# Two feed-forward layers rebuilt: weights stationary, activations come out transposed, gates read back broadcast

### What does this kernel compute?

```python
x = x + tanh(g_xattn[0]) * gated_convolution(ctx, layernorm(x))      # 16 heads, 256 taps
x = x + tanh(g_ffn[0])   * ffn0(layernorm(x))
x = x + tanh(g_xattn[1]) * wkv(time_decay, time_first, layernorm(x), ctx)   # a scan over tokens
x = x + tanh(g_ffn[1])   * ffn1(layernorm(x))

# ffn0: 64 routed experts of width 32, top 6 by sigmoid score, at most 128 tokens each,
#       and a shared expert of width 64
scores = sigmoid(x @ w_gate)                    # the 6 best, divided by their sum
h = silu(x @ w_up_gate[e]) * (x @ w_up_value[e])
y = sum_e gate[token, e] * (h @ w_down[e])  +  shared(x)

# ffn1: 8 experts of width 176, top 2 by softmax, and a shared expert of width 352
```

### What was edited?

The feed-forward layers go over pairs of batches (`TB = 2`, 256 tokens). A stationary block of 128 x 128 weights meets 256 transposed tokens, moving. A group is 256 hidden features: two blocks of gate columns and two of value columns, 24 matmuls of 256 columns. The features come out on partitions, as the down product needs them, and `turn_h` is gone. Layer 0 takes nine groups a pair (the first is the shared expert), layer 1 seven, against twice six and twice five chunks. Since the gate now differs along the free axis and is shared by the partitions of an expert, the gates of a pair are turned (`gT`), copied (`gates_copied`), written to DRAM, and read back broadcast over partitions, four transfers a group in layer 0, into one of three buffers `G`. GpSimd multiplies `av` with `G` in place, and takes over the low part of the activations from VectorE (`low`). Up products run six groups ahead of the down products. Routing handles two batches in one instruction where it can. The scan of a pair runs two steps behind. Layer 1's weights arrive in eleven transfers, most of them over layer 0's. All loops are unrolled.

```diff
-KT = 3
-CP = KT * P
-LAG = 3
+TB = 2
+TOK = TB * R
+UPB = NT * 2 * P
+UPG = 2 * UPB
+NG0, NG1 = 1 + E0 * H0 // TOK, 7
+LAG = 6
+AVR = LAG + 1
+GR = 3
...
+            def gates(q):
+                n, g = place(q)
+                i = weighed(q) - 1
+                if i >= GR:
+                    sp.wait_ge(hw_ok, i - GR + 1)
+                for j, row, rows, expert in gate_rows(n, g):
+                    if j is None:
+                        src = bass.AP(gate_d.tensor, (n * E0 + expert) * TOK, [[0, rows], [4 * TOK, 2], [1, TOK]])
+                        sp.dma_start(G[row:row + rows, i % GR], src).then_inc(G_in[i % GR], 16)
...
+            def gates_out(n):
+                sp.wait_ge(gts_ok, n + 1)
+                experts = E0 if n < NPAIR else E1
+                sp.dma_start(gate_d[n * E0:n * E0 + experts, :], gts[0:experts, :]).then_inc(gate_out, 16)
...
-            def weigh(q, par, weights, experts, width):
-                pool.wait_ge(av_ok, q + 1)
-                if not (isinstance(q, int) and q < 2):
-                    pool.wait_ge(hT_ps, q - 1)
-                pool.tensor_tensor(hw[:, par, 0:width].rearrange("p (e h) -> p e h", e=experts),
...
+                pool.wait_ge(G_in[i % GR], 16 * landed(i))
+                pool.wait_ge(av_ok, q + 1)
+                pool.tensor_tensor(av[:, q % AVR, j:2], av[:, q % AVR, j:2], G[:, i % GR, j:2], ALU.mult)\
                     .then_inc(hw_ok, 1)
...
+            def low(q):
+                pool.wait_ge(hT_hi_ok, q + 1)
...
+                    pool.tensor_tensor(hT_lo[:, q % 2], av[:, q % AVR], hT_hi[:, q % 2].bitcast(F32),
+                                       ALU.subtract).then_inc(hT_lo_ok, 1)
...
+            def high(q):
+                if first_weighed(*place(q)) < 2:
+                    act.wait_ge(hw_ok, weighed(q))
...
+                    act.activation(hT_hi[:, q % 2].rearrange("p j k -> p (j k)"),
+                                   av[:, q % AVR].rearrange("p j k -> p (j k)"), ACT.Copy).then_inc(hT_hi_ok, 1)
...
+            def gT(n):
+                experts = E0 if n < NPAIR else E1
+                pe.wait_ge(g_ok, n + 1)
...
+                for i in range(TB):
+                    mm = turn(GT[0:experts, i * P:(i + 1) * P], g_tok[:, i, 0:experts])
+                mm.then_inc(gT_ps, 1)
...
-                        mm = pe.matmul(U[upar][:, half, 0:width], xp[:, xpar, t, :], w(low, t, a, a + width),
+                        mm = pe.matmul(dst, w[:, col + t * step:col + t * step + P], xp[:, n % 2, t, :],
                                        start=(i == 0), stop=(i == len(parts) - 1))
...
-            def turn_h(q, par, width):
-                pe.wait_ge(hw_ok, q + 1)
-                if not (isinstance(q, int) and q < 2):
-                    pe.wait_ge(hT_lo_ok, q - 1)
-                for k in range(tiles(width)):
-                    mm = turn(HT[par][:, k * P:(k + 1) * P], hw[:, par, k * P:(k + 1) * P])
-                mm.then_inc(hT_ps, 1)
...
+            for q in range(QN + LAG):
+                m, g = place(min(q, QN - 1))
+                if q < QN:
+                    p, s = m - 2, g - late(m)
+                    up(q)
...
+                if q >= LAG:
+                    down(q - LAG)
```

More of the change, by code:

```diff
@@ L24 @@
 LN_EPS = 1e-5
-KT = 3
-CP = KT * P
-E0, H0, TOP0, CAP0, HS0 = 64, 32, 6, 128, 64
[L34 to L39, removed]
-E1, H1, TOP1, HS1 = 8, 176, 2, 352
[L44 to L54, removed]
+Y0 = 4
@@ L58 @@
[L58 to L66, removed]
-LAG = 3
[L68 to L75, removed]
+LOW_EARLY = 9
+L0 = 4
+EARLY1 = 3
@@ new lines, with place, first_weighed, weighed @@
+WA = EARLY1 * UPG
+LATE_UP = SH0
+LATE_DOWN = SH0 + (NG1 - EARLY1) * UPG
+W1 = NG1 * (UPG + 2 * C)
+SHARED1 = 3
+WK = 12
+def place(q):
+    n = max(m for m in range(STEPS) if QS[m] <= q)
+    return n, q - QS[n]
+def first_weighed(n, g):
+    if n < NPAIR:
+        return 2 if g == 0 else 0
+    return (2, 1)[g] if g < 2 else 0
+def weighed(q):
+    return sum(first_weighed(*place(k)) < 2 for k in range(q + 1))
+def gate_rows(n, g):
+    if n < NPAIR:
+        return [(None, k * H0, H0, 8 * (g - 1) + k) for k in range(P // H0)]
+    pieces = []
+    for j in range(first_weighed(n, g), 2):
+        at = (2 * g + j - SHARED1) * P
+        end = at + P
+        row = 0
+        while at < end:
+            n_rows = min(end, (at // H1 + 1) * H1) - at
+            pieces.append((j, row, n_rows, at // H1))
+            row, at = row + n_rows, at + n_rows
+    return pieces
@@ L78, with landed @@
+GATED = [q for q in range(QN) if first_weighed(*place(q)) < 2]
+PIECES = [len(gate_rows(*place(q))) for q in GATED]
+def landed(i):
+    return sum(PIECES[k] for k in range(i % GR, i + 1, GR))
+SPLIT_AT = {(1, 1): 0, (1, 3): 1, (1, 7): 2, (2, 1): 3, (2, 3): 4, (2, 7): 5,
+            (3, 3): 6, (3, 4): 7, (3, 5): 8, (3, 6): 9, (3, 7): 10, (3, 8): 11,
+            (4, 0): 12, (4, 1): 13, (4, 2): 14, (4, 3): 15, (4, 4): 16, (4, 5): 17, (4, 6): 18,
+            (5, 0): 19, (5, 1): 20}
 S_GATE, S_TD, S_FS = 0, 4, 4 + NT
@@ L153, in build @@
[L153 to L165, removed]
@@ L305, in _ @@
                 sp.dma_start(w1_raw[:, part], w1[:, part]).then_inc(w1_in[i], 16)
[L306 to L315, removed]
+            values(0)
@@ new lines, in _ @@
+            values(1)
+            gates_out(0)
+            for n in range(STEPS):
+                sp.wait_ge(gate_out, 16 * (n + 1))
+                if n == NPAIR:
+                    late_weights(6)
+                for g in range(1, QS[n + 1] - QS[n]):
+                    gates(QS[n] + g)
+                    if n == NPAIR - 1 and g > 3:
+                        late_weights(g - 4)
+                    if n in (NPAIR - 1, NPAIR) and g == 3:
+                        values(n - 1)
+                if n == NPAIR - 1:
+                    late_weights(5)
+                if n == NPAIR:
+                    late_weights(7)
+                if n > NPAIR:
+                    for i in range(TB):
+                        result(n - NPAIR - 1, i, n - NPAIR)
+                if n < STEPS - 1:
+                    gates_out(n + 1)
@@ L316, in _ @@
+            for i in range(TB):
+                result(NPAIR - 1, i, NPAIR + i)
             sp.wait_ge(out_done, 16 * B)
@@ L359, in _ @@
                         z_of(0, hg + 1, h, z0_pool)
[L360 to L362 removed]
+                    if h == 0:
+                        low0(hg)
+            for m in range(NHG - 1, LOW_EARLY):
                 low0(m)
@@ L487, in _, with weigh @@
-            step1(0, 0, True, False)
-            with pool.Fori(0, (B - 2) // 2) as i:
-                for k in range(2):
-                    step1(2 * i + (k + 1), 1 - k, False, False)
-            step1(B - 1, 1, False, True)
+            def weigh(q):
+                j = first_weighed(*place(q))
+                if j == 2:
+                    return
+                i = weighed(q) - 1
+                pool.wait_ge(G_in[i % GR], 16 * landed(i))
+                pool.wait_ge(av_ok, q + 1)
+                pool.tensor_tensor(av[:, q % AVR, j:2], av[:, q % AVR, j:2], G[:, i % GR, j:2], ALU.mult)\
+                    .then_inc(hw_ok, 1)
@@ new lines, in low1 @@
+            def low1(u):
+                pool.wait_ge(s1_hi, u + 1)
+                raw, hi, lo = split_at(u)
+                pool.tensor_tensor(lo, raw, hi.bitcast(F32), ALU.subtract).then_inc(s1_lo, 1)
+            rstd(0)
+            pool.wait_ge(xn_ok, TB)
+            low0(LOW_EARLY)
+            xT_low(0)
+            for m in range(LOW_EARLY + 1, NP0 - 1):
+                low0(m)
+            rstd(1)
+            low0(NP0 - 1)
+            xT_low(1)
+            for q in range(QN + LAG - 1):
+                m, g = place(min(q, QN - 1))
+                if q >= LAG - 1:
+                    low(q - (LAG - 1))
+                if q >= QN:
+                    continue
+                p = m - 2
+                last = QS[m + 1] - QS[m] - 1
+                if 0 < m < STEPS - 1 and g == 0:
+                    rstd(m + 1)
+                if 0 <= p < NPAIR and g == last:
+                    divided(p)
+                weigh(q)
+                if 0 < m < STEPS - 1 and g == 1:
+                    xT_low(m + 1)
+                if 0 <= p < NPAIR and g == 3:
+                    with_values(p)
+                if 0 < m <= NPAIR and g == 6:
+                    rstd2(m - 1)
+                if (m, g) in SPLIT_AT:
+                    low1(SPLIT_AT[m, g])
@@ L614, in _ @@
-            step1(0, 0, True, False)
-            with act.Fori(0, (B - 2) // 2) as i:
-                for k in range(2):
-                    step1(2 * i + (k + 1), 1 - k, False, False)
-            step1(B - 1, 1, False, True)
+                if q > 1:
+                    act.wait_ge(av_ok, q - 1)
+                if q < QS[NPAIR] and q % NG0 == 0:
```

(162 more changed lines are left out.)

987 lines of the change are left out of this document (391 added, 596 removed).

### What did one profiled run look like?

The page is one execution under the profiler, slowest core; times in us unless marked ns, Lnnn a source line. Parts: engine busy times, 40 slices in busy tenths (PEclk is TensorE's granted clock), DMA queues, the critical chain, the costliest instruction groups (busy, mean ns, idle before and its releaser), DMA issues.

```text
span 391.0 us, 7732 instructions
## 1 busy us (share of the span) xinstructions
PE 363.2 (93%) x2320; PEld 328.5 (84%) x2320; DVE 265.4 (68%) x703; ACT 165.4 (42%) x361; POOL 203.2 (52%) x263
## 2 busy tenths in 40 slices
PE   0699996999999999999999999998899999999997
PEld 0444435998998999899999999897899999999996
DVE  4599997565687787869788786868445545444543
ACT  1275001263552737263462727454245262634522
POOL 2599996586626454553636444884323223241321
PEclk9999995899999999999999999999899999999999
DMA  5994100910000000000000031000000000000000
GB/s 166 338 422 151 38 0 14 418 47 3 0 2 1 2 0 0 0 0 0 0 0 0 0 125 66 1 2 0 15 1 15 1 13 13 0 13 0 13 14 14
DMA packets 6852, 18.66 MB, mean 48 GB/s; under 512 B 528, under 2 KB 4784, under 8 KB 6192
## 3 DMA queue, kind: packets, MB, share of 16 engines
q1 hardware_dynamic: 6832, 18.41, 13.0%
HBM read 17.34 MB, written 1.07 MB: 47 GB/s over the span
## 4 chain that ended last, share of the span: by engine, by line
PE 58%; DVE 14%; issue 10%; ACT 9%; POOL 4%; DMA 3%; DVEq 1%; POOLq 0%; ACTq 0%
PE U L709 27%; PE DN L732 12%; PE HT L624 5%; PE U L651 4%; PE U L655 4%; PE U L653 4%; ACT L537 2%; DVE sb_ L1045 2%; POOL hw L382 2%; PE M L624 2%; DVE mask L954 2%; DMA taps_with_d<-padded 2%; DVE av L1011 1%; ACT hT_hi L544 1%; POOL w_lo L417 1%
## 5 line engine op out<-in xcount | busy, mean ns | idle before, releaser
L382 POOL TENSOR_TENSOR hw<-av,g 128x384 f32<-128x384 f32 (+2 forms) x88 | 69.8, 794 | 124.4 <-DVE av L1011 53.9
L537 ACT ACTIVATE sil<-U 128x384 f32<-128x384 f32 (+2 forms) x88 | 41.0, 466 | 165.8 <-PE U L709 129.2
L1011 DVE TENSOR_TENSOR av<-sil,U 128x384 f32<-128x384 f32 (+2 forms) x88 | 45.6, 518 | 51.6 <-ACT sil L537 34.1
L732 PE MATMUL DN<-w_hi,hT_hi 128*128 128x256 f32 x248 | 69.9, 310 | 0.5 <-POOL w_lo L417 0.5
L732 PE MATMUL DN<-w_lo,hT_hi 128*128 128x256 f32 x248 | 62.6, 281 | 0.0
L1016 DVE TENSOR_TENSOR hT_lo<-HT,hT_hi 128x384 fp32r<-128x384 f32 (+1 forms) x88 | 46.4, 527 | 12.2 <-ACT hT_hi L544 11.9
L709 PE MATMUL U<-w_hi,xT_hi 128*128 128x384 f32 (+1 forms) x192 | 50.0, 342 | 0.0
L709 PE MATMUL U<-w_lo,xT_hi 128*128 128x384 f32 (+1 forms) x192 | 48.1, 332 | 0.0
L732 PEld LDWEIGHTS DN<-w_hi,hT_hi 128*128 128x128 f32 x248 | 46.8, 189 | 0.8 <-POOL w_lo L417 0.8
L732 PEld LDWEIGHTS DN<-w_lo,hT_hi 128*128 128x128 f32 x248 | 47.1, 190 | 0.0
L732 PE MATMUL DN<-w_hi,hT_lo 128*128 128x256 f32 x248 | 44.5, 284 | 2.2 <-DVE hT_lo L1016 2.2
(11 more groups left out here) (125 smaller groups left out, 644.0 us busy)
## 6 DMA issues: line engine op xcount, KB each, us to landing
w_raw<-in_w SPq DMA_DIRECT2D x4, 1600.0 KB, 15.0
w_raw<-in_w SPq DMA_DIRECT2D x4, 880.0 KB, 9.0
tz<-taps_with_d SPq DMA_DIRECT2D x4, 512.0 KB, 5.2
w_raw<-in_w SPq DMA_DIRECT2D x4, 384.0 KB, 4.6
xs<-in_x SPq DMA_DIRECT2D x2, 512.0 KB, 5.1
cr<-in_ctx_rev SPq DMA_DIRECT2D x2, 512.0 KB, 5.6
ct<-in_ctx_t SPq DMA_DIRECT2D x1, 1024.0 KB, 6.5
out_x<-xs SPq DMA_DIRECT2D x8, 128.0 KB, 1.7
```

The costliest lines, as they stand in the source:

```text
L382: pool.tensor_tensor(hw[:, par, 0:width].rearrange("p (e h) -> p e h", e=experts), av[:, 0:width].rearrange("p (e h) -> p e h", e=experts) ...
L537: act.activation(sil[:, 0:width], U[par][:, 0, 0:width], ACT.Silu).then_inc(sil_ok, 1)
L732: mm = pe.matmul(DN[:, 0:C], h[:, par, k * P:(k + 1) * P], w(low, c * KT + k), start=(c == 0 and i == 0), stop=(c == chunks - 1 and i == l ...
L1011: dve.tensor_tensor(av[:, 0:width], sil[:, 0:width], U[par][:, 1, 0:width], ALU.mult).then_inc(av_ok, 1)
```

### How long did it take before?

| | before |
|---|---|
| median of 3 runs | 392.48 us |
| the profiled execution: its time, its span | 392.75 us, 391.0 us |
| TensorE (PE) busy, share of the span | 363.2 us, 93% |
| VectorE (DVE) | 265.4 us, 68% |
| GpSimd (POOL) | 203.2 us, 52% |
| ScalarE (ACT) | 165.4 us, 42% |
| first up product of layer 0 starts at | 66.99 us |
| 300 to 380 us (layer 1): PE busy | 80.0 of 80 us |

### Did it help?

Run time went up by 5.1%.

The kernel became slower: 412.43 us (411.78 to 414.38, four runs) against 392.55 us, a ratio of 1.0514 with a 95% interval of 1.0478 to 1.0549. The forecast was 363.5 us, 355 to 375.

A forecast was written before the change was run, and what follows sets the result against it. The prediction took TensorE to bound the kernel from its first up product on: 392.5 - 29 (transposes) + 3 (start and end) is about 366, less 2 to 3 for old layer-change stalls, forecast 363.5 us, range 355 to 375.

The forecast's parts named there:

- the transposes of the activations: On TensorE: three transposes with the switch into the down series cost 0.33 us; dropping them for 88 chunks saves 29 us.
- the smaller switches: On TensorE: walking over pairs halves switches into small products, giving back about the 1.5 us that 16 gate transposes add.
- 1464 short up products: On TensorE: 1464 matmuls of 256 columns take 171 us, against 172 us for the old up products; nothing gained or lost.
- start and end cost 3 us more: Two batches normalised before the first transpose, and last six down groups through two split-activation buffers: together 3 us more.
- GpSimd's two operations take 1.2 us: Per 4.2 us TensorE group: two 512-column GpSimd operations, 1.2 us each, 3.6 with layer 1 splits; fits, barely around layer change.
- the first one: From the first up product at 67 us to the end, TensorE bounds the kernel and hardly waits, so its matmuls are counted.
- stalls of the old layer change: At the layer change: stalls of the old kernel go, taking 2 to 3 us off the sum of about 366 us.
- The rival way to 400 us: GpSimd's operations stay at 1.89 us and pace the 60 weighed groups, or wait for DRAM gates: 400 us; slower 0.10.

### Why was the prediction wrong?

The main cause: VectorE and GpSimd hold each other up while both work on SBUF. The change put two 512-column operations of 1.3 us a group onto GpSimd, so VectorE's routing and scans, short operations of which the next depends on the last, were held up until GpSimd's operation ended; TensorE, which takes their results in program order, idled 41 us in place of 10 and ran 51 us at half clock in place of some 14. Shown by runs: with these two operations cut to 8 of 256 columns the kernel took 377.7 us in place of 412.4; with operations put back behind them that read SBUF but yield nothing that is used (the reading filler), it took 408.5 us again, and with fills of about the same length, which read nothing (the writing filler), 391.0 us. So of the 34.7 us some 17 hang on reads of SBUF by GpSimd; about 13 came back with the fills, by their own hold on VectorE or by GpSimd's full queue, which was not separated.

The Trainium skill, SBUF — State Buffer, section Who interferes with whom, says that an operation of VectorE with two inputs in SBUF contends with one of GpSimd that reads SBUF and not with one that only writes. The trace agrees: the product of two 16-element tiles took 840 ns in the changed kernel, 782 with the reading filler, 174 with the writing one. The same section of the Trainium skill says that VectorE in a two-port mode contends with GpSimd, and that `tensor_scalar`, the normalisation's instruction, can enter such a mode. The 825 ns of the normalisation beside the writing filler fit it; beside the reading filler it took 408 ns, and there the filler took 1.18 to 1.20 us in place of 1.06. No run shows in which mode the instruction ran.

Point by point:

- That the transposes of the activations would go and save 29 us was right. With the smaller switches, work on TensorE at full clock fell by about 32 us (310 to 278 us, at half weight for stretches at half clock).
- That 1464 short up products cost as much as 864 long and 192 short ones was right: 0.117 us apart in layer 1 after, as forecast.
- That start and end cost 3 us more was right in size: the first up product began 2.6 us later (between 0.1 us earlier and 2.3 us later in the kernels of the experiments), and the last down groups waited for GpSimd 1.2 us in all.
- That GpSimd's two operations take 1.2 us and "fit" was right for GpSimd's own time (1.30 and 1.32 us in a group of 4.2 us) and was the wrong question. What they do to VectorE was not asked, though the profile before had VectorE at 68% and GpSimd at 52%.
- The step that failed is the first one: that from the first up product on the kernel is bound by TensorE, which hardly waits. It held for the kernel before (10 us idle in 324) and was carried over to the kernel after without a reason; the sum counted TensorE's matmuls, no chain through VectorE, and even took 2 to 3 us off for stalls of the old layer change. In its place idle time rose by 31 us and the loss to half clock by an estimated 18 us. In the changed kernel a scan took 0.97 us on the mean, where four took 1.35 us together while GpSimd was idle, and products of 16 elements took 0.8 us and more.
- The rival way to 400 us, GpSimd pacing the groups or gates late from DRAM, was not what happened: GpSimd's weighing waited 1.8 us for the gates' transfers in all, and TensorE's down products 3.2 us for GpSimd's low part.

Two things besides. VectorE as such is not short of time: with the low part's subtraction back on it, 29.8 us more work, the kernel took 404.8 us, faster than 412.4. And it is not the place of one request: with the gates turned one group later the time was 410.3 us, and the wait for the scan's result behind it grew from 3.6 to 9.7 us. With GpSimd's two operations cut to 8 columns 22.5 us of idle time are left, 10.8 us of them waits for the scan's result, and some 17 us at half clock. Part of that is still the same hold: three of the four sets of scans ahead of these waits met GpSimd's splits of layer 1's weights and took 2.39 to 3.50 us, where the fourth took 1.36. For the rest the bunching of two batches' work ahead of the request is a possible cause, which was not isolated: with scans over 8 of 128 tokens from the second pair on, and GpSimd as busy as ever, the time was 398.5 us.

### What carries over to other kernels?

Before moving elementwise work to an idle GpSimd, or from PSUM inputs to SBUF inputs, list VectorE's operations that work in SBUF alone and price each one at up to the length of GpSimd's operation, above all the chains of short ones. The sign stood in the trace of the kernel before, where VectorE's same normalisation on the same shape has two lengths (count | busy us, mean ns):

```profile
L920 DVE TENSOR_SCALAR xn<-xs,mv,rs 128x256 f32 (+1 forms) x16 | 12.2, 761 | 0.0
L1035 DVE TENSOR_SCALAR xn<-xs,mv,rs 128x256 f32 (+1 forms) x8 | 3.3, 408 | 0.0
```

The longest of the first line, 1.91 us from 62.71 us on, ran beside a split of 1.87 us on GpSimd that had begun at 62.60.

When an engine at the front runs its queue in order, an account of its own work is a lower bound: follow every chain that it asks for, and add what each wait costs again at the lower clock. To tell interference from latency, put a filler behind a shortened operation, once with and once without reads of SBUF.

### What did the runs show of the hardware that was not expected?

- A product of two 16-element tiles on VectorE took 840 ns on the mean in the changed kernel; beside GpSimd operations that only write it took 174 ns.
- GpSimd fills that read nothing still slow VectorE's normalisation of 256 columns, from 408 to 825 ns on the mean, and the kernel with them took 13.3 us more than without.
- VectorE's product that reads one input from PSUM took 684 ns in the changed kernel, 683 with the reading filler, 684 with the writing one and 684 with GpSimd's two operations cut short: it was not touched by what GpSimd did.
- During or right behind each of TensorE's seven waits of 3.3 to 4.8 us in the feed-forward layers, 3.4 or 6.8 us of records at a granted clock of 0.51 to 0.53 began; so they did behind some shorter ones (2.9 us before 80.8, 2.0 before 99.4, 1.9 before 233.2). By the estimate above this made the loss more than half as large again (31 us idle, 18 us clock).
